# Graph and linear attention in one kernel: where queries are read and shifted, and where the early attention residual is added

**Profile.** How to read it: one execution, slowest core, us unless ns; L and a number is a source line. 1 busy time by engine, 2 the same in 40 slices (tenths; PEclk the granted TensorE clock), 3 DMA queues, 4 the chain that set the end, 5 groups by cost and what they waited for, 6 DMA issues and landing times. The chain is left out here.

```text
span 1847.3 us, 26140 instructions
## 1 busy us (share of the span) xinstructions
PE 1583.3 (86%) x8891; PEld 1291.1 (70%) x8891; DVE 1280.0 (69%) x2990; ACT 994.2 (54%) x2634; POOL 1154.0 (62%) x882
## 2 busy tenths in 40 slices
PE   5989668999887699997865999978677999589999
PEld 3445357999644599995444999954466999478998
DVE  6348876677699767766986667679874665577623
ACT  2645425666554366665532666655334767259633
POOL 3418875778888678787785678888854878240000
PEclk9989888999998899998987999999778999799999
DMA  7656564556765655567555556685695555320002
GB/s 168 193 172 177 152 149 132 151 145 169 193 161 151 159 149 159 155 168 196 152 137 141 145 143 163 174 205 140 172 201 151 136 160 158 101 57 1 1 1 70
DMA packets 206237, 263.78 MB, mean 143 GB/s; under 512 B 119412, under 2 KB 151918, under 8 KB 206106
## 3 DMA queue, kind: packets, MB, share of 16 engines
q0 software_dynamic: 148128, 164.73, 36.0%
q1 hardware_dynamic: 56370, 95.84, 18.6%
q10 hardware_dynamic: 1608, 1.56, 0.3%
HBM read 190.42 MB, written 70.70 MB: 141 GB/s over the span
## 5 line engine op out<-in xcount | busy, mean ns | idle before, releaser
L509 POOL DMA_INDIRECT QWB<-q_tab,dst_i x400 | 539.6, 1349 | 183.2 <-issue 114.0
L516 POOL DMA_INDIRECT KV<-kv_tab,src_i x400 | 540.1, 1350 | 171.5 <-issue 118.5
L1325 PE MATMUL bank<-hT,w_big 128*128 128x125 f32 x4000 | 474.2, 277 | 0.0
L1325 PEld LDWEIGHTS bank<-hT,w_big 128*128 128x128 f32 x4000 | 464.4, 195 | 0.3
L1334 PE MATMUL bank<-w_down,hg 128*125 128x256 f32 x2000 | 454.8, 380 | 0.0
L1334 PEld LDWEIGHTS bank<-w_down,hg 128*125 128x125 f32 x2000 | 367.6, 189 | 51.0 <-ACT hg L1094 0.2
L1094 ACT ACTIVATE hg<-bank,b_mix 128x125 f32<-128x125 f32 x800 | 226.0, 372 | 70.4 <-PE bank L1325 69.8
L1381 PE MATMUL bank<-w_qkv,hT 128*125 128x512 f32 x400 | 200.7, 626 | 0.0
L1083 ACT ACTIVATE hT<-bank,ln 128x125 f32<-128x125 f32 x200 | 90.0, 450 | 161.1 <-PE bank L1309 156.2
L751 DVE SCALAR_TENSOR_TENSOR S<-S,same 125x264 f32<-125x264 f32 x320 | 158.7, 496 | 11.3
L1376 PE MATMUL bank<-w_qkv,hT 128*125 128x256 f32 x400 | 113.3, 408 | 56.6 <-ACT hT L1084 32.5
(11 more groups left out here) (239 smaller groups left out, 2111.8 us busy)
## 6 DMA issues: line engine op xcount, KB each, us to landing
log<-S SPq DMA_DIRECT2D x80, 595.0 KB
QWB<-q_tab,dst_i POOLq DMA_INDIRECT x400, 4.5
KV<-kv_tab,src_i POOLq DMA_INDIRECT x400
kv_tab<-kvs SPq DMA_DIRECT2D x5, 1137.5 KB
log<-S SPq DMA_DIRECT2D x80, 69.1 KB
w_big<-in_L_mix_W SPq DMA_DIRECT2D x4, 1024.0 KB, 10.4
w_down<-in_L_mix_W SPq DMA_DIRECT2D x4, 1024.0 KB, 17.9
xm<-in_x SPq DMA_DIRECT2D x5, 560.0 KB
```

The source lines that it names most:

```text
L509: gp.indirect_dma_start(out=Q[:, b % 2, t, :], out_offset=None, in_=q_tab, in_offset=bass.IndirectOffsetOnAxis(ap=dst_i[:, b * T + t:b * T ...
L516: gp.indirect_dma_start(out=KV[:, b % 2, t, :], out_offset=None, in_=kv_tab, in_offset=bass.IndirectOffsetOnAxis(ap=src_i[:, b * T + t:b * ...
L1325: ins = mm(psH(i, half)[:, k, :], w_big[:, c, (4 * half + k) * 128:(4 * half + k + 1) * 128], columns_in[:, c, :], start=(c == 0), stop=(c ...
```

**Old kernel.**

| | before |
|---|---|
| time, median of 3 runs | 1857.66 us (1855.58 to 1864.36) |
| the profiled execution's own time | 1849.36 us |
| its span, granted TensorE clock | 1847.3 us, 0.932 |
| busy: PE / DVE / ACT / POOL | 1583.3 / 1280.0 / 994.2 / 1154.0 us |
| share of the span | 86% / 69% / 54% / 62% |
| context matmuls of the last layer | near 1333 us |

**Computes.**

```python
def _linear_attn(x, Wq, Wk, Wv, Wo, bo):
    q = softmax(split(x @ Wq) * scale, axis=-1)      # per row and head, over 32 features
    k = softmax(split(x @ Wk) * scale, axis=-2)      # over the 3125 rows
    v = split(x @ Wv)
    context = einsum('bhnd,bhne->bhde', k, v)
    return merge(einsum('bhnd,bhde->bhne', q, context)) @ Wo + bo
for i in range(4):
    h = layernorm(x, ln1[i]);  x = x + _linear_attn(h, ...)
    h = layernorm(x, ln2[i]);  x = x + gelu(h @ W1[i] + b1[i]) @ W2[i] + b2[i]
```

**Change tried.** ScalarE copies each tile's queries out of PSUM to `qe`, and TensorE's next write to that bank waits for this copy. VectorE then shifts five tiles at a time in SBUF: one reduction for 40 maxima and one subtraction, in place. Groups 0 to 2 are shifted and normalised in stage "a" (the shift as the next group starts, the sums three tiles on); groups 3 and 4 at steps 0, 2, 5 and 7 of the FFN, with their exponentials on ScalarE at steps 1 and 6. For the first ten tiles of attention, TensorE adds the old `xm` by one more matmul with the identity, and ScalarE copies the sum from PSUM to `xm`.

```diff
+EARLY = 3
@@ VectorE
+            def shifted_queries(L, g):
+                v.wait_ge(q_read, L * NT + g * G + G)
+                rows = group(qe, g).rearrange("p j (h d) -> p (j h) d", d=DH)
+                link(nc.vector.tensor_reduce(out=s40[:, :], in_=rows, axis=AX.X, op=ALU.max))
+                nc.vector.tensor_tensor(rows, rows, s40[:, :].unsqueeze(2).to_broadcast([P, G * HEADS, DH]), ALU.subtract).then_inc(qsub, 1)
@@ VectorE, stage a
                 for i in range(NT):
                     g, j = i // G, i % G
-                    ps = psQ(i).rearrange("p (h d) -> p h d", d=DH)
-                    v.wait_ge(q_done, L * NT + i + 1)
-                    link(nc.vector.tensor_reduce(out=mx8[:, j, :], in_=ps, axis=AX.X, op=ALU.max))
-                    nc.vector.tensor_tensor(qe[:, i, :].rearrange("p (h d) -> p h d", d=DH), ps,
-                                            mx8[:, j, :].unsqueeze(2).to_broadcast([P, HEADS, DH]), ALU.subtract).then_inc(qsub, 1)
-
                     if i:
                         n_max = largest_key(i - 1, n_max)
+                    if j == 0 and 0 < g <= EARLY:
+                        shifted_queries(L, g - 1)
...
-                    if g and j == 1:
+                    if j == 3 and 0 < g <= EARLY:
                         query_sums(L, g - 1)
@@ VectorE, stages c and f
                 for i in range(AHEAD):
-                    attended(i)
                     if i:
                         attended_stats(i - 1)
                     edges(EDGES["c", L, i])
-                    if i == G + 1:
-                        query_sums(L, NG - 1)
...
+                    for g in range(EARLY, NG):
+                        if i == (g - EARLY) * G:
+                            shifted_queries(L, g)
+                        if i == (g - EARLY) * G + 2:
+                            query_sums(L, g)
@@ ScalarE
+                def query_weights(L, g):
+                    act.wait_ge(qsub, L * NG + g + 1)
+                    nc.scalar.activation(group(qe, g), group(qe, g), ACT.Exp, scale=MIX_SCALE).then_inc(qexp, 1)
+
+                def attended(i):
+
+                    act.wait_ge(at_done, L * NT + i + 1)
+                    nc.scalar.activation(xm[:, i, :], psA(i), ACT.Copy).then_inc(at_free, 1)
@@ ScalarE, stage a
+                    act.wait_ge(q_done, L * NT + i + 1)
+                    nc.scalar.activation(qe[:, i, :], psQ(i), ACT.Copy).then_inc(q_read, 1)
                     act.wait_ge(kv_done, L * NT + i + 1)
...
-                    if j == G - 1:
-                        act.wait_ge(qsub, L * NT + i + 1)
-                        nc.scalar.activation(group(qe, g), group(qe, g), ACT.Exp, scale=MIX_SCALE).then_inc(qexp, 1)
+                    if j == 1 and 0 < g <= EARLY:
+                        query_weights(L, g - 1)
@@ ScalarE, stages c and f
                     turned(("q", L, i + 1))
+                    attended(i)
...
+                    for g in range(EARLY, NG):
+                        if i == (g - EARLY) * G + 1:
+                            query_weights(L, g)
@@ TensorE
-                        pe.wait_ge(qsub, L * NT + i - 1)
+                        pe.wait_ge(q_read, L * NT + i - 1)
...
                     for c in range(C):
-                        ins = mm(psA(i), columns_in[:, c, :], m_sb[:, c, :], start=(c == 0), stop=(c == C - 1))
+                        ins = mm(psA(i), columns_in[:, c, :], m_sb[:, c, :], start=(c == 0), stop=(c == C - 1 and i >= AHEAD))
+                    if i < AHEAD:
+                        ins = mm(psA(i), ident[0:P, 0:P], xm[:, i, :], start=False, stop=True)
                     ins.then_inc(at_done, 1)
```

More of the change, by code:

```diff
@@ L320, in gps_kernel @@
         e_exp, e_state, e_scat = sem("weights_ready"), sem("sums_ready"), [sem(f"sums_stored{k}") for k in range(2)]
-        q_done, kv_done, kv_read, qsub, qexp = sem("queries_done"), sem("keys_values_done"), sem("keys_values_read"), sem("q_shifted"), sem("q_exponentiated")
+        q_done, kv_done, q_read, kv_read, qsub, qexp = (sem("queries_done"), sem("keys_values_done"), sem("queries_read"), sem("keys_values_read"),
+                                                        sem("q_shifted_by_group"), sem("q_exponentiated_by_group"))
         q_norm = sem("queries_normalised")
@@ L1391, in _ @@
                 mm(psX[0:P, 256:512], ones[:, 0:P], dg[:, :, :].rearrange("p c n -> p (c n)"), start=True, stop=True).then_inc(km_b, 1)
-                pe.wait_ge(qsub, L * NT + NT)
+                pe.wait_ge(q_read, L * NT + NT)
                 i = 0
```

**After the run.** New time over old: 0.9856, so faster.

| | before | after |
|---|---|---|
| time, median of 4 runs each | 1856.82 us | 1828.12 us (1827.49 to 1832.09) |
| ratio after / before | | 0.9856, 95% interval 0.9827 to 0.9885 |
| span of the profiled execution, granted clock | 1847.3 us, 0.932 | 1826.5 us, 0.937 |
| busy DVE / ACT / POOL | 1280.0 / 994.2 / 1154.0 us | 1251.6 / 1044.7 / 1174.5 us |

What follows compares the result with a forecast made beforehand. VectorE was taken to bound stages "a" and "c", TensorE the early FFN. Gains less FFN and gather losses gave about 15 us in three layers and 11 in the first, 56 us in all: 1801 us, range 1778 to 1832.

Steps and rivals of the forecast that it cites:

- the projection stage: Stage "a", bound by VectorE: 15.4 us of VectorE work leaves per layer, worth about 16 us at its 92% busy share.
- the 4 us held back for the first layer: First layer: fewer edge steps in stage "a", so a gain of 11 us was forecast against about 15 in the others.
- Scaling up by the busy share of 92%: Stage "a": 15.4 us less VectorE work was taken as about 16 us of time, VectorE being busy 92%.
- The first attention tiles: Stage "c", bound by VectorE: ten additions and one normalisation go, 7.6 us; the longer TensorE and ScalarE chain returns 1 to 2.
- Waits for gathered rows: Whole layer: GpSimd has almost no idle time left, so waiting for gathers takes back about 5 us per layer.
- The sum of 338 us of GpSimd time: Whole layer: 205 gathers with gaps need some 338 us, leaving GpSimd almost no idle time in a 345 us layer.
- A fixed 1.35 us for a gather: GpSimd's gathers: each was counted at 1.35 us plus an issue gap of near 0.3 us.
- The FFN loses 2 us a layer: First eight FFN steps, TensorE-bound: 12.7 us of VectorE work arrives where a third of VectorE is free; 2 us allowed.
- The rival: FFN: late ScalarE inputs stall TensorE 7 us at four places per layer, 112 us, ending near 1877 us; slower given 0.05.

**Why the prediction was wrong: the gain was set too high, and the gathers took back half.**

The main cause of the measured outcome: the change takes VectorE work out of the projection stage, and with four of ten gathers left out of both kernels that is worth 56.5 us (1808.57 to 1752.07 us). With all gathers in place it is worth 28.7 us (1856.82 to 1828.12 us), because GpSimd's stream of gathers then limits that stage in every layer. The forecast of 56 us already had 20 us taken off for the gathers, so that it equals the 56.5 us is a coincidence. Before the gathers it had counted about 80 us, or 76 if the 4 us held back for the first layer are taken off, where 56.5 us were measured; and for the gathers 20 us, where they cost 28. Of the 27 us that are missing, some 20 come from gains set too high and some 8 from the gathers.

- *VectorE bounds the projection stage; 15.4 us of its work go, worth 16 us a layer.* This step failed in size. With fewer gathers VectorE's work in the stage fell by 12.7 us a layer (341.3 to 290.6 us in four) and the stage by 11.8; with all gathers the stage fell by 5. The work was added up from recorded lengths of 0.42 us a pass, but after the subtraction of a tile the next instruction starts 0.34 us after its start, so part of these lengths is overlap. Scaling up by the busy share of 92% was not borne out either: VectorE stays idle about 12 us of the third layer's stage before the change and with fewer gathers after it, 7.9 us of these then for ScalarE's copies. And the mechanism held fully only in the third layer, from which it was read. In the second and fourth, 60 and 61 gathers and other GpSimd instructions with their gaps already filled the 100.6 us of the stage before the change; leaving gathers out made these two stages shorter by 6 us with no change to VectorE's program.
- *The first attention tiles gain 7.6 us less 1 to 2 us a layer, because VectorE bounds them.* This step failed, in the mechanism too. The stages between projection and FFN lost 10.6 us in four layers, 2.7 us each, and with fewer gathers 2.0 us each. Of the 36 us of the third layer's stage VectorE was busy 27.5 and waited 6.6 for TensorE's attention matmuls; after the change it waits 6.8 for ScalarE's copies of the same tiles. The additions left VectorE, but the chain through them stayed as long. With only the residual addition moved to TensorE and ScalarE these stages fell by 7.6 us and the kernel by 5.2 (1854.15 to 1848.99 us).
- *Waits for gathered rows give back 5 us a layer.* Right in kind, too small: they took 28 us (56.5 less 28.7), 7 us a layer, or 34 us against the 22.6 us that the change is worth with the store's wait (below) moved out of both kernels. The sum of 338 us of GpSimd time in a layer of 345 us came true in the third layer (some 339 of 346), but the 5 us did not follow from it. The projection stage of that layer is filled by gathers and their gaps, 88.4 of 88.8 us, and the few us that GpSimd has left lie in the FFN, where it can run only two batches ahead. A fixed 1.35 us for a gather was wrong too: it moved to 1.38 us in the mean, because a gather takes longer when it starts within a VectorE pass with two inputs in SBUF. With the maxima and sums of three query groups held in PSUM 12 to 15 us came back. About half of what this took off the gathers belonged to the new in-place subtractions, the rest to normalisations that the kernel before also had in this stage.
- *The FFN loses 2 us a layer to the extra VectorE passes.* Too much: the steps stayed at 8.4 us with 12.5 us more VectorE work in 120 us, and with fewer gathers the FFN stages took 811.6 us without the change and 812.0 us with it. In the last layer one step grew by 8.8 us, through the wait for a log store that was issued after a 3.2 MB reload. Moving the reload away removed that wait from both kernels and left a gap of 22.6 us, so this wait is not the missing gain.
- *The rival, TensorE stalling 7 us at four places of each FFN.* It did not occur in any layer: but for the one step of the last layer above, the FFN steps kept their lengths to within 0.5 us.

By terms, over four layers: the projection stage was forecast at 64 us (60 with the 4 held back for the first layer) and gave 47, the first attention tiles at 24 and gave 8, the FFN at 8 lost and lost none, the gathers at 20 lost and lost 28. The errors in the FFN term and in the others partly cancel, which is luck.

**What to carry to other kernels.**

When an engine is relieved, add up the next engine's stream in that very stage, gaps between instructions included, and do so in every layer: in the layer read for the forecast it took 92.1 of 96.9 us, and in two of the others all of the stage. In this kernel GpSimd may run two batches ahead, and what it had left in the FFN did not shorten the projection stage. Add up an engine's work from starts, not from recorded lengths, where instructions overlap. Before moving a VectorE pass from PSUM to SBUF beside GpSimd gathers, count the gathers that will start within passes with two SBUF inputs, those that are there already too; a small second operand can be kept in PSUM at no cost to the pass (1.49 us either way).

**What the runs showed of the hardware.**

- A gather of 125 rows, of 256 or 520 floats, keeps GpSimd busy 1.21 us at least and is followed by a gap of 0.30 us, whatever the row's length. If it starts within one of the five-tile VectorE passes over the queries with two SBUF inputs it takes 1.92 to 2.18 us in the mean, and up to 2.50 us; within a reduction over the same tiles 1.21 us; within such a pass with one operand in PSUM 1.21 us in 17 of 18 cases.
- The subtraction over five tiles takes 1.49 us with its second operand in SBUF or in PSUM.
- A VectorE subtraction over 125x256 is recorded with 0.42 us, and the next instruction starts 0.34 us after its start.
- A small store that the sync engine issues after a bulk load can wait long: with the reload of the skip rows ahead of it, a log store held ScalarE 25.7 us; with the reload in pieces behind the stores, the step of 30.5 us took 8.4 us. With four of ten gathers left out the wait was gone too, so the order of issue alone does not make it.
